# u kept turned in DRAM between the row pass and the column pass of a two-direction scan

### Which function is being tuned?

```python
xi = silu(depthwise_conv3x3(x @ w_in) + b_conv)          # 192 channels: 6 heads of 32
xs = stack([xi_rows, xi_cols, xi_rows[::-1], xi_cols[::-1]])
x_dbl = einsum('blkd,kcd->blkc', xs, x_proj_weight)      # dt (6), B (16), C (16)
dt = softplus(dts + dt_bias);  decay = exp(dt * -exp(A_logs))
# over the 4096 tokens t of each of the four orders, per head:
h = decay[t] * h + (dt[t] * u[t])[:, None] * B[t][None, :]
y[t] = h @ C[t] + u[t] * D
y = y_row + y_col                                        # merged, layer norm, @ w_out
```

### What does the change do?

In the row pass TensorE turns two rows at once, undoubled (96 partitions x 128 tokens to 128 partitions x 96 channels, twice), ScalarE copies each row out of PSUM to both partition halves of an SBUF ring `ut` of 16 chunks that lies where `bct` lies, and the sync engine stores each row in a DRAM tensor `u_tokens`. The column pass has no transposes of u: four columns are fetched by one DMA, and ScalarE copies them to the other partition half. `scale_u` reads `ut` in both passes. The sums of the column pass are added into y in y's own order, the PSUM operand being read in the other order. Three warm-up calls of two products each are added to TensorE, and the two last waits before the projection change places.

```diff
+UPAIRS = 8
+UQUADS = 4
+AHEAD = 2
+        utok = nc.dram_tensor("u_tokens", (images, NC // 4, H, 4 * DI), F32, kind="Internal").ap()
-        ud = take(4 * HALF * 2 * Q, ring_at0).rearrange("p (s g k t) -> p s g k t", s=4, g=HALF, k=2)
+        ut = bct_flat[:, 0:2 * UPAIRS * DI].rearrange("p (s n) -> p s n", s=2 * UPAIRS)
...
-            return y4[:, :, cs, :] if o == 0 else y4[:, :, :, cs].rearrange("p g h w -> p g w h")
+            return y4[:, :, cs, :] if o == 0 else y4[:, :, :, cs]
+        def y_sums(o, q):
+            return y_bank(q) if o == 0 else y_bank(q).rearrange("p g c t -> p g t c")
...
+            def store_row_pair(img, p):
+                sp.wait_ge(uc_ready, img * NC + 2 * p + 2)
+                for k in range(2):
+                    sp.dma_start(utok[img, :, 2 * p + k, :].rearrange("q (w n) -> q w n", w=4), ut[0:Q, (2 * p + k) % (2 * UPAIRS), :]).then_inc(ut_stored[p % UPAIRS], 16)
+            def fetch_quad(img, q):
+                if q == 0:
+                    sp.wait_ge(g_ready, (img + 1) * (2 * NC // CB))
+                    for k in range(UPAIRS):
+                        sp.wait_ge(ut_stored[k], (img + 1) * (32 * NP // UPAIRS))
+                if q >= UQUADS:
+                    sp.wait_ge(up_ready, img * (2 * NC) + NC + 4 * (q - UQUADS + 1))
+                s = 4 * (q % UQUADS)
+                sp.dma_start(ut[0:Q, s:s + 4, :].rearrange("p s n -> p (s n)"), utok[img, q]).then_inc(uq_in[q % UQUADS], 16)
...
+                warm(2, 4)      # before the first resampling; two more warm(2, 0): after it, and before project_out
...
+                    def turn_pair(p):
+                        if p >= 2:
+                            pe.wait_ge(uc_ready, img * NC + 2 * (p - 1))
+                        apart(pe)
+                        for g in range(HALF):
+                            i = nc.tensor.transpose(bank[p % 2][:, g * C:(g + 1) * C],
+                                                    u4[:, g, 2 * p:2 * p + 2, :].rearrange("p a b -> p (a b)"), ident(C))
+                        i.then_inc(ut_ready, 1)
...
+                        for p in range(AHEAD):      # row pass, ahead of sums()
+                            turn_pair(p)
...
-                    def turn_u(c):
...
                     def turn_u_later(c):
-                        if c >= 2:
-                            turn_u(c)
+                        p, k = divmod(c, 2)
+                        if o == 0 and k == 0 and p + AHEAD < NP:
+                            turn_pair(p + AHEAD)
...
-                    def copy_u_twice(c):
-                        reuse(act, ut_ready, n0, c, 4)
-                        ac(ud[0:C, c % 4], chunk(u4, o, c).unsqueeze(2).broadcast_to((C, HALF, 2, Q)),
-                           ACT.Copy).then_inc(uc_ready, 1)
+                    def keep_twice(c):
+                        p, k = divmod(c, 2)
...
+                        for d in range(2):
+                            i = ac(ut[Q * d:Q * d + Q, c % (2 * UPAIRS), :], bank[p % 2][Q * k:Q * k + Q, 0:DI], ACT.Copy)
+                        i.then_inc(uc_ready, 1)
+                    def double_quad(q):
+                        act.wait_ge(uq_in[q % UQUADS], img * (16 * NC // 4 // UQUADS) + 16 * (q // UQUADS + 1))
+                        s = 4 * (q % UQUADS)
+                        ac(ut[Q:2 * Q, s:s + 4, :], ut[0:Q, s:s + 4, :], ACT.Copy).then_inc(uq_ready, 1)
...
-                    skewed([(2, copy_u_later), (0, decay), (-3, state_in), (-5, keep_inner)])
+                    skewed([(0, decay), (0, copy_u_later), (-3, state_in), (-5, keep_inner)])
...
                     def scale_u(c):
-                        dve.wait_ge(ut_ready, n0 + (c + 1))
+                        if o == 0:
+                            dve.wait_ge(uc_ready, img * NC + c + 1)
+                        elif c % 4 == 0:
+                            dve.wait_ge(uq_ready, img * (NC // 4) + c // 4 + 1)
...
-                                        bank[c % 2][:, 0:R * DH].rearrange("p (r d) -> p r d", r=R),
+                                        ut[:, c % (2 * UPAIRS), :].rearrange("p (r d) -> p r d", r=R),
...
-                            v.tensor_tensor(y_chunks(o, q), y_chunks(o, q), y_bank(q), ALU.add).then_inc(inner_kept, 1)
+                            v.tensor_tensor(y_chunks(o, q), y_chunks(o, q), y_sums(o, q), ALU.add).then_inc(inner_kept, 1)
```

More of the change, by code:

```diff
@@ L200, in build @@
         state_at = at[0]
-        bct = take(2 * 4 * CB * Q).rearrange("p (k g t) -> p k g t", k=2, g=4)
+        bct_flat = take(2 * 4 * CB * Q)
+        bct = bct_flat.rearrange("p (k g t) -> p k g t", k=2, g=4)
+        ut = bct_flat[:, 0:2 * UPAIRS * DI].rearrange("p (s n) -> p s n", s=2 * UPAIRS)
         st = take(2 * NST)
@@ L208, in build @@
         ring_at0 = at[0]
-        ud = take(4 * HALF * 2 * Q, ring_at0).rearrange("p (s g k t) -> p s g k t", s=4, g=HALF, k=2)
-        up = take(4 * R * DH).rearrange("p (s n) -> p s n", s=4)
+        up = take(4 * R * DH, ring_at0 + 4 * HALF * 2 * Q).rearrange("p (s n) -> p s n", s=4)
         ring_at = at[0]
@@ L317, in build @@
         decf_laid, decb_laid = sem("decf_laid"), sem("decb_laid")
-        uc_ready = sem("uc_ready")
+        uc_ready, uq_ready = sem("uc_ready"), sem("uq_ready")
+        ut_stored = [sem(f"ut_stored{k}") for k in range(UPAIRS)]
+        uq_in = [sem(f"uq_in{k}") for k in range(UQUADS)]
         tok_ready, tok_out, tok_dve = sem("tok_ready"), sem("tok_out"), sem("tok_dve")
@@ L524, in lay_forward_decays @@
                              dec[0:C, 0:SLOT].unsqueeze(1).broadcast_to((C, DH, SLOT))).then_inc(decf_laid, 16)
-            for img in range(images):
-                for o in range(2):
-                    lay_forward_decays(img * 2 + o)
+            def store_row_pair(img, p):
[11 more added lines that the diff above has]
+                sp.dma_start(ut[0:Q, s:s + 4, :].rearrange("p s n -> p (s n)"), utok[img, q]).then_inc(uq_in[q % UQUADS], 16)
+            for img in range(images):
+                lay_forward_decays(img * 2)
+                for p in range(NP):
+                    store_row_pair(img, p)
+                for q in range(UQUADS):
+                    fetch_quad(img, q)
+                lay_forward_decays(img * 2 + 1)
+                for q in range(UQUADS, NC // 4):
+                    fetch_quad(img, q)
                 if img + 1 < images:
@@ L667, in _ @@
                     job[0] += 1
+                warm(2, 0)
                 all_drained()
@@ L842, in _ @@
                             cb(o, b)
+                        for p in range(AHEAD):
+                            turn_pair(p)
                         sums()
+                        pe.wait_ge(uc_ready, img * NC + 2)
                     else:
@@ L993, in _ @@
                     ph.meet(wait=o == 0)
+                pe.wait_ge(ch_ready, (img + 1) * 2 * NP)
+                warm(2, 0)
                 pe.wait_ge(carry_added, (img + 1) * 2 * NQ)
-                pe.wait_ge(ch_ready, (img + 1) * 2 * NP)
                 def project_out(n):
@@ L1124, in tokens_out @@
                         i.then_inc(tok_out, 1)
-                    def copy_u_twice(c):
-                        reuse(act, ut_ready, n0, c, 4)
-                        ac(ud[0:C, c % 4], chunk(u4, o, c).unsqueeze(2).broadcast_to((C, HALF, 2, Q)),
-                           ACT.Copy).then_inc(uc_ready, 1)
+                    def keep_twice(c):
+                        p, k = divmod(c, 2)
+                        if k == 0:
+                            act.wait_ge(ut_ready, img * NP + p + 1)
+                            if p >= UPAIRS:
+                                act.wait_ge(ut_stored[p % UPAIRS], img * (32 * NP // UPAIRS) + 32 * (p // UPAIRS))
+                                act.wait_ge(up_ready, n0 + 2 * (p - UPAIRS) + 2)
+                        for d in range(2):
[5 more added lines that the diff above has]
+                        ac(ut[Q:2 * Q, s:s + 4, :], ut[0:Q, s:s + 4, :], ACT.Copy).then_inc(uq_ready, 1)
                     def move_bc(o, b, ring=4, bk=None):
@@ L1184, in _ @@
                     softplus_ln()
+                    if o == 0:
+                        for c in range(2 * AHEAD):
+                            keep_twice(c)
                     decays_of_sums()
-                    for c in range(2):
-                        copy_u_twice(c)
+                    if o == 1:
+                        for q in range(AHEAD):
+                            double_quad(q)
                     ph.end()
                     def copy_u_later(c):
-                        if c >= 2:
-                            copy_u_twice(c)
+                        if o == 0 and c + 2 * AHEAD < NC:
+                            keep_twice(c + 2 * AHEAD)
+                        q, k = divmod(c, 4)
+                        if o == 1 and k == 0 and q + AHEAD < NC // 4:
+                            double_quad(q + AHEAD)
                     def state_in(c):
```

(8 more changed lines are left out.)

### Where does the old version spend its time?

The page is one execution under the profiler, slowest core; times in us unless marked ns, Lnnn a source line. Parts: engine busy times, 40 slices in busy tenths (PEclk is TensorE's granted clock), DMA queues, the critical chain, the costliest instruction groups (busy, mean ns, idle before and its releaser), DMA issues.

```text
span 1337.8 us, 44004 instructions; the slowest of 8 cores (1315.4 to 1337.8 us)
## 1 busy us (share of the span) xinstructions
PE 1224.8 (92%) x19096; PEld 878.6 (66%) x19096; DVE 805.6 (60%) x1392; ACT 645.4 (48%) x1494; POOL 426.3 (32%) x661
## 2 busy tenths in 40 slices
PE   4999999989989988889999999999899999898897
PEld 4887853456558755558997878534555586555587
DVE  4422249958864479965353122499587654799554
ACT  2544314446654457745125443145466544576451
POOL 5000000017666237765000000000166660576640
PEclk9999999989999989999659999999899999899999
DMA  6000000000000010040010000000100000100001
GB/s 112 2 1 1 1 0 1 0 19 11 4 3 2 3 25 4 4 73 2 13 37 1 1 1 2 1 0 0 26 4 4 3 3 2 26 4 4 2 3 48
DMA packets 33310, 15.25 MB, mean 11 GB/s; under 512 B 32288, under 2 KB 32864, under 8 KB 32992
## 3 DMA queue, kind: packets, MB, share of 16 engines
q1 hardware_dynamic: 31776, 12.14, 4.6%
q10 hardware_dynamic: 1344, 0.30, 0.1%
HBM read 6.10 MB, written 3.15 MB: 7 GB/s over the span
## 4 chain that ended last, share of the span: by engine, by line
PE 80%; DVE 11%; issue 4%; ACT 2%; DMA 1%; ACTq 1%; DVEq 0%; PEldq 0%
PE bank L982 9%; PE bank L710 7%; PE bank L698 7%; PE bank L925 7%; PE bank L890 6%; PE bank L869 5%; PE bank L911 5%; PE bank L965 5%; PE bank L758 4%; DVE arena L1486 4%; PE bank L787 4%; PE bank L1004 4%; PE bank L720 2%; PE bank L546 2%; PE bank L814 2%
## 5 line engine op out<-in xcount | busy, mean ns | idle before, releaser
L1309 POOL TENSOR_TENSOR arena<-arena 128x96 f32<-128x96 f32 x256 | 127.4, 516 | 362.7 <-ACTq L351 362.7
L390 POOL TENSOR_TENSOR arena<-arena 128x384 f32<-128x384 f32 x128 | 145.2, 1134 | 111.2 <-ACT arena L1212 96.4
L1608 DVE TENSOR_TENSOR r<-a,tri 128x768 f16<-128x768 f16 x256 | 166.0, 649 | 1.1 <-PE bank L890 0.9
L1309 POOL TENSOR_TENSOR arena<-ecum,arena 128x96 f32<-128x96 f32 x256 | 135.3, 560 | 85.5 <-PE bank L965 70.9
L890 PE MATMUL bank<-r,after 128*128 128x384 f16 x512 | 127.2, 329 | 14.2 <-DVE arena L390 10.5
L1128 ACT ACTIVATE arena<-arena 96x256 f32<-96x256 f32 x256 | 136.7, 536 | 0.5
L1080 ACT ACTIVATE arena<-bank,bias 128x384 f32<-128x384 f32 x144 | 83.7, 581 | 102.9 <-PE bank L698 99.4
L1465 DVE COPY arena<-bank 96x384 f32<-96x384 f32 x48 | 39.3, 818 | 152.7 <-PE bank L710 152.5
L1486 DVE SCALAR_TENSOR_TENSOR arena<-arena,wconv 96x1024 f32<-96x1024 f32 x88 | 112.2, 1280 | 23.0 <-ACT arena L1106 20.5
L982 PE MATMUL bank<-arena 32*32 32x128 f32 x3072 | 125.3, 271 | 0.0
L1657 DVE TENSOR_TENSOR arena<-arena,bank 96x512 f32<-96x512 f32 x64 | 63.9, 998 | 98.8 <-PE bank L982 98.6
(11 more groups left out here) (167 smaller groups left out, 2035.4 us busy)
## 6 DMA issues: line engine op xcount, KB each, us to landing
arena<-dec SPq DMA_DIRECT2D x4, 780.0 KB, 7.2
arena<-in_x SPq DMA_DIRECT2D x2, 1536.0 KB, 12.2
out<-arena SPq DMA_DIRECT2D x8, 384.0 KB, 2.9
arena<-in_x SPq DMA_DIRECT2D x2, 768.0 KB, 16.5
cst<-in_consts SPq DMA_DIRECT2D x1, 483.0 KB, 4.4
wbc<-in_wbc SPq DMA_DIRECT2D x1, 192.0 KB, 3.3
arena<-in_W2T ACTq DMA_DIRECT2D x1, 144.0 KB, 4.8
arena<-in_W ACTq DMA_DIRECT2D x1, 144.0 KB, 13.6
```

The costliest lines, as they stand in the source:

```text
L390: return eng.tensor_tensor(mk[:, c % WRING].rearrange("p (r t) -> p r t", r=R), decays, gm3[:, c, :].unsqueeze(1).broadcast_to((128, R, Q) ...
L1309: return tt(own_rows(c), rc(weight)[:, c, :].rearrange("p (g r) -> p g r", g=HALF).unsqueeze(3).broadcast_to((128, HALF, RH, N)), tok3[:, ...
L1608: v.tensor_tensor(r16[:, c % 2].rearrange("p k (t r) -> p k t r", r=R), a16[:, :, R * c:R * c + R].unsqueeze(2).broadcast_to((128, 2, Q, R ...
```

### How fast was the old version?

| what | us |
|---|---|
| time, median of 3 runs | 1327.1 (1325.99 to 1327.22) |
| the profiled execution: its own time | 1339.81 |
| its span, slowest core (core 0) | 1337.8 |
| spans of the other cores | 1315.4 to 1324.5 |
| TensorE busy in the span | 1224.8 (92%) |
| VectorE busy | 805.6 (60%) |
| ScalarE busy | 645.4 (48%) |
| GpSimd busy | 426.3 (32%) |
| TensorE's share of the chain that ended last | 80% |

### What was expected?

Three engines near 1.2 us a chunk plus some waits were taken to bound the loops. Savings of 64 times 0.10 and 64 times 0.19, about 18 us an image, 37 in all, less 2, gave 1292 us (1270 to 1312, 8 in 10).

### Did it help?

The edit cost 2.3% of the run time.

The changed kernel takes 1358.5 us (1356.8 to 1361.6) against 1327.1 before: 1.0233 times as long, 95% interval 1.0203 to 1.0264. It is 31 us slower, where 35 us less (1292) was forecast.

A forecast was written before the change was run, and what follows sets the result against it.

The forecast's parts named there:

- TensorE falls from 1.32 and 1.35 us busy a chunk to about 1.16 in the row loop and 1.04 in the column loop: Main loops: row pass keeps half of the 0.31 us a chunk of turns, column pass none; TensorE falls to 1.16 and 1.04.
- ScalarE goes to about 1.2 us a chunk in the row loop: Row loop: two copies of about 0.34 us a chunk replace one of about 0.41, taking ScalarE from 0.97 to about 1.2.
- with three engines near 1.2 and some waits left, the row loop takes 1.33: Row loop: 1.33 us a chunk expected against about 1.43 before, a gain of 64 times 0.10 us.
- The additions into y fall to about 0.7 us: Column loop, VectorE: additions walked in y's order go from 1306 ns to about 0.7 us, taking 0.15 off each chunk.
- The read of u from SBUF saves VectorE a little: Column loop: reading u from SBUF takes a little more off VectorE, which with the additions comes to 1.2 us a chunk.
- the forecast period of 1.30 us: Column loop: 1.30 us a chunk expected against 1.49 before, a gain of 64 times 0.19 us.
- Preparation, carry stages and warm-up products come out about even: Outside the main loops: stages change by about a microsecond, warm-up products mostly fill waits; 2 us allowed against.
- The strongest way to the other side: In-order ScalarE waits 1.5 us at each of 32 fetched quads, eating the gain: 1340 us; slower overall given 0.05.

### Why was the prediction wrong?

The forecast was 1292 us, and the changed kernel takes 1358.5 against 1327.1 before.

**The main cause of the measured 31 us is a place in an engine's order.** TensorE can only form the next states once ScalarE has copied out the last ones. The change put ScalarE's copies of u between the exponential, for which ScalarE waits, and this state copy, and made them two of 325 ns a chunk in the row pass. That closes a ring through both engines: 3.33 us for two chunks of the row loop in the stretch looked at, against 2.81 when TensorE alone set it. With the state copy put ahead of the u copies and nothing else changed, the kernel took 1333.0 us instead of 1358.5, and the row loops 94.6 us instead of 103.5. The kernel before, with its one copy of u a chunk moved behind the exponential, became slower in its turn, from 1328 to 1346 us.

**A part of the missing gain is VectorE's second operand.** u in SBUF makes the multiplication by dt an operation with two SBUF inputs. Beside GpSimd's products it takes 518 ns in the mean instead of 352. In the kernel before, reading that operand from SBUF and nothing else took the time from 1328 to 1356 us, and the f16 product (649 to 752 ns) and GpSimd's weighting (516 to 587) lengthened with it. In the changed kernel with its order mended, a multiplication that reads PSUM in the column pass took 14 us off, to 1319.3 (the bank holds no u there, so this form serves for the time alone). The page "SBUF — State Buffer" of the Trainium skill, section "Who interferes with whom", says that a VectorE instruction with two SBUF inputs and a GpSimd instruction that reads SBUF contend for a shared port pair, which is held for a whole instruction. The records agree. In the changed kernel's loops, over all cores, 299 of these multiplications ran beside no GpSimd operation and none took over 360 ns; the 1749 others took 544 in the mean and up to 1152. With u in PSUM none took over 373, beside GpSimd or not.

Point by point:

- *TensorE falls from 1.32 and 1.35 us busy a chunk to about 1.16 in the row loop and 1.04 in the column loop, its transposes being halved and gone*: the transposes went from 512 to 128, and the busy time to about 1.22 (62.3 us for some 51 chunks) and 1.16 (64.7 us for 55 to 56). The direction was right, but only six tenths of each saving came, and it mattered no more.
- *ScalarE goes to about 1.2 us a chunk in the row loop, from copies of 0.34 us*: the copies measured 0.325, and the busy time 1.33. The failed step is the next one, *with three engines near 1.2 and some waits left, the row loop takes 1.33*: it took the busiest engines' sums, with a small allowance, as the period. The period was 1.62 (103.5 us for 64 chunks), set by a ring in which no engine is full. The diff showed the exchange of `decay` and `copy_u_later`, and the prediction did not price it.
- *The additions into y fall to about 0.7 us*: 673 ns. Alone, this part made the kernel 0.6% faster (1321.7 us).
- *The read of u from SBUF saves VectorE a little, on top of the additions' 0.15 us a column chunk*: the sign was wrong, 166 ns a chunk more instead of less. The f16 product lengthened too, from 644 to 826 ns in the column loop, which the place of u alone does not explain: it took 836 with u read from PSUM. So VectorE was busy 1.45 us a column chunk, not 1.2, 95% of the time, and the forecast period of 1.30 us became 1.52.
- *Preparation, carry stages and warm-up products come out about even*: they did, within a few microseconds: the loops' 33 us cover the 31.
- *The strongest way to the other side is ScalarE waiting for the fetched quads, to 1340 us*: not what happened. Without any stores or fetches the changed kernel took 1360.4 us, the same within 0.2%. It was the right engine, ScalarE holding TensorE up, but by its order and not by the DMAs.

The two causes do not close the gap to the forecast. Of the 66 us between 1292 and 1358.5 the order is worth 25 and the operand in the column pass 14; 27 are left. At 1319.3 us the row loops take 94.1 us where 85 were forecast (89.9 before the change), and the column loops 88.4 where 83 were. That rest is not shown. Two findings speak against the SBUF read as the main reason in the row loop: in the kernel before it lengthened the row loops by 1 us only, and in the kernel of 1319.3 us VectorE has 11% of the row loop's chain of waits, ScalarE and GpSimd together 43%. ScalarE, which with its two copies a chunk is busy 74 of 85 us there, is the likelier reason, but no run takes one of these copies away. A form that reads PSUM in the row pass was not tried either, since the turns write those banks during that loop.

### What carries over to other kernels?

When work is moved to an engine with room, look at what it will stand in front of in that engine's order: if an operation that another engine waits for follows it, its whole duration can enter the other engine's chain, however idle the engine is on average. Write the ring of waits down and add up its parts before summing busy time. And before an operand is moved from PSUM to SBUF, ask whether the operation then has two SBUF inputs while GpSimd runs; put the work that nobody waits for behind the copy that somebody waits for.

### What did the runs show of the hardware?

- The same 128x192 f32 product of VectorE, one operand from PSUM, took 335 to 373 ns in all loops of the kernel before, with GpSimd at work or not. With both operands in SBUF it took 341 to 360 ns in the changed kernel when no GpSimd operation ran beside it, and up to 1152 when one did, with means of 562 and 437 ns in a row and a column loop of core 0. So the place costs nothing as long as GpSimd is quiet.
- A 128x768 f16 product with both inputs in SBUF behaves alike: with u read from PSUM, at most 548 ns without GpSimd in the column loops, and 891 in the mean with it.
- GpSimd pays as well: in the column loop, with the order mended, its 128x96 product took 793 ns in the mean beside VectorE's SBUF reads and 502 when u came from PSUM.
- An f32 addition of 96x512 by VectorE into SBUF took 1306 ns walking y with a stride of 64 elements, and 673 walking runs of 4 elements, although the PSUM operand was then the one read with a stride of 64. The page "SBUF — State Buffer" of the Trainium skill, section "Door 1: The DMA port swizzle", says that SBUF has lines of 16 bytes, four f32, and that an access that goes to a new line pays for it. The halving agrees with it.
- 9.4 MB written and 12.4 MB read a core in the changed kernel, against 3.1 and 6.1 without the stores and fetches of u, made no difference that could be seen in the time (1358.5 and 1360.4 us).
